# A decoder layer on one core: the feed-forward head woven into cross attention's last two steps, and the first Q rotated by VectorE

## The diff under test

The feed-forward object is now made together with cross attention's, with its buffers laid where cross attention's last steps no longer read, and its PSUM banks in another order. Its head (loads, scales, first normalisation, transposes, decoding of blocks 0 to 2, and the whole of step 0) is listed between the instructions of cross attention's last two steps, in three `..._tail` functions; GpSimd normalises the first four batches instead of VectorE, and VectorE decodes blocks 2 and 3 after step 0's sums. In linear attention's closing, the attention's first pieces are listed in another order, and the first Q is rotated by VectorE while GpSimd rotates the first K; GpSimd's constants that only later steps need are set after that. The diff, without buffers, PSUM banks and what only moved:

```diff
         steps(0, True)
+        attention.start_scalar(act)
         attention.trigonometry(act)
         with act.Fori(1, GROUPS // 2) as it:
             steps(it, False)
-        attention.start_scalar(act)
         high_o(TOTAL - 3, 1)
         attention.ctx_high(act, 0, 0)
         high_o(TOTAL - 2, 0)
+        attention.copy_k(act, 0)
         attention.x_high(act, 0)
-        attention.copy_k(act, 0)
         high_o(TOTAL - 1, 1)
         attention.copy_q(act, 0)
 
...
                     project_o(n0 + s - 4, (s - 4) % 2, wo[(s - 4) // NB])
 
         steps(0, True)
+        attention.start_tensor(pe)
         with pe.Fori(1, GROUPS // 2) as it:
             steps(it, False)
-        attention.start_tensor(pe)
         k_by_v(TOTAL - 1, 1)
         numerator(TOTAL - 2, STEPS - 2, TOTAL // 4)
         attention.turn_ctx(pe, 0, 0)
         turn_o(TOTAL - 3, 1)
         project_o(TOTAL - 4, 0, wo[1])
         numerator(TOTAL - 1, STEPS - 1, TOTAL // 4)
-        attention.turn_x(pe, 0)
         turn_o(TOTAL - 2, 0)
         project_o(TOTAL - 3, 1, wo[1])
         pe.wait_ge(attention.w_lo, 2)
         attention.project_k(pe, 0, 0)
+        attention.turn_x(pe, 0)
         turn_o(TOTAL - 1, 1)
         project_o(TOTAL - 2, 0, wo[1])
         attention.project_q(pe, 0, 0)
+        attention.project_q(pe, 0, 1)
         project_o(TOTAL - 1, 1, wo[1])
-        attention.project_q(pe, 0, 1)
 
     @block.vector
     def _(dve):
...
                     add_y(n0 + s - 4, (s - 4) % NB)
 
         steps(0, True)
+        attention.start_vector(dve)
         attention.angles(dve)
         with dve.Fori(1, GROUPS // 2) as it:
             steps(it, False)
-        attention.start_vector(dve)
-        dve.wait_ge(y_added, done(TOTAL - NB + 1))
-        attention.variances(dve, 0)
         place_kv(TOTAL - 1, 1)
         divide(TOTAL - 2, 0)
         low_o(TOTAL - 3, 1)
+        attention.ctx_low(dve, 0, 0)
         add_y(TOTAL - 4, NB - 4)
-        attention.normalise(dve, 0)
-        attention.ctx_low(dve, 0, 0)
+        dve.wait_ge(y_added, done(TOTAL - NB + 1))
+        attention.variances(dve, 0)
         divide(TOTAL - 1, 1)
         low_o(TOTAL - 2, 0)
+        attention.normalise(dve, 0)
         add_y(TOTAL - 3, NB - 3)
+        attention.copy_tables(dve, 0)
+        low_o(TOTAL - 1, 1)
         attention.x_low(dve, 0)
-        low_o(TOTAL - 1, 1)
         add_y(TOTAL - 2, NB - 2)
-        attention.copy_tables(dve, 0)
         attention.normalise(dve, 1)
+        attention.rotate_first_q(dve)
         add_y(TOTAL - 1, NB - 1)
...
+    def rotate_first_q(self, dve):
+
+        full = [P, self.H, self.HD]
+        cos = self.tables_now[:, 0:1, :].to_broadcast(full)
+        sin = self.tables_now[:, 1:2, :].rearrange("p a (f e) -> p a f e", e=2).to_broadcast([P, self.H, self.HD // 2, 2])
+        rows = self.rows["q"][:, :].rearrange("p (h e) -> p h e", h=self.H)
+        swapped = self.rows["q"][:, :].rearrange("p (h f e) -> p h f e", h=self.H, e=2)[:, :, :, ::-1]
+        by_cos, by_sin = [self.probs[0][:, 4 * i:4 * i + 4, :].rearrange("p h t -> p (h t)") for i in range(2)]
+        dve.wait_ge(self.q_copied, done(0))
+        dve.wait_ge(self.tables_copied, done(0))
+        dve.tensor_tensor(by_cos.rearrange("p (h e) -> p h e", h=self.H), rows, cos, ALU.mult)
+        dve.tensor_tensor(by_sin.rearrange("p (h f e) -> p h f e", h=self.H, e=2), swapped, sin, ALU.mult)\
+            .then_inc(self.first_parts, 1)
+        dve.wait_ge(self.first_parts, 1)
+        dve.tensor_tensor(self.rotated["q"][:, :], by_cos, by_sin, ALU.add).then_inc(self.q_rotated, 1)
...
-        LAST = range(2 + 2 * LOOPS, NB + 1)
+        LAST = range(2 + 2 * LOOPS, NB - 1)
...
-            for m in range(NB - 4, NB):
+            for m in range(NB - 4, NB - 1):
                 place_max(m, m % 2)
+            self.after.first_loads(sp)
...
             pool.wait_ge(self.linear_kv_done, linear_over)
-            invert(0)
             for i in range(2):
                 q_slots, k_slots = self.slots["q"][i], self.slots["k"][i]
-                pool.memset(q_slots[:, :, 3 * HD:self.SLOT].bitcast(F32), 0.0).then_inc(self.const_set, 1)
-                pool.memset(k_slots[:, :, 3 * HD:3 * HD + 2].bitcast(F32), -1.0).then_inc(self.const_set, 1)
-                pool.memset(k_slots[:, :, 3 * HD + 2:self.SLOT].bitcast(F32), 0.0).then_inc(self.const_set, 1)
+                pool.memset(q_slots[:, :, 3 * HD:self.SLOT].bitcast(F32), 0.0).then_inc(self.slots_set, 1)
+                pool.memset(k_slots[:, :, 3 * HD:3 * HD + 2].bitcast(F32), -1.0).then_inc(self.slots_set, 1)
+                pool.memset(k_slots[:, :, 3 * HD + 2:self.SLOT].bitcast(F32), 0.0).then_inc(self.slots_set, 1)
+            invert(0)
             self.rotate(pool, "k", 0)
             pool.wait_ge(self.linear_y_added, linear_over)
+            self.add_bias(pool, 0)
             pool.memset(self.max_turn[:, 2 * H:].bitcast(F32), 0.0).then_inc(self.const_set, 1)
             for i in range(2):
                 pool.memset(self.values[i][:, :, HD:HD + 1], 1.0).then_inc(self.const_set, 1)
                 pool.memset(self.values[i][:, :, HD + 1:32], 0.0).then_inc(self.const_set, 1)
-            pool.wait_ge(self.const_set, self.CONSTS)
-            self.rotate(pool, "q", 0)
-            self.add_bias(pool, 0)
...
             dve.tensor_copy(self.ident_r[:, :], self.ident[:, :]).then_inc(self.ident_made, 1)
+            dve.wait_ge(self.slots_set, 6)
+            for w in "qk":
+                self.fill_slots(dve, w, 0, 0)
             self.variances(dve, 1)
-            for w in "kq":
-                self.fill_slots(dve, w, 0, 0)
-            dve.wait_ge(self.const_set, self.CONSTS)
...
+    def tensor_tail(self, pe, ffn):
+
+        b = self.NB - 1
+        self.logits_t(pe, b - 1, 0, 2)
+        self.turn_out(pe, b - 1, 0)
+        self.logits(pe, b, 1, 3)
+        self.weigh_values(pe, b - 1, 0, 2)
+        self.logits_t(pe, b - 1, 0, 3)
+        ffn.turn_scales(pe)
+        self.turn_max(pe, b, False)
+        ffn.turn_x(pe, 0)
+        self.weigh_values(pe, b - 1, 0, 3)
+        ffn.turn_x(pe, 1)
+        self.turn_out(pe, b - 1, 1)
+        self.logits_t(pe, b, 1, 0)
+        ffn.turn_x(pe, 2)
+        self.turn_attn(pe, b - 1, False)
+        self.weigh_values(pe, b, 1, 0)
+        self.logits_t(pe, b, 1, 1)
+        ffn.turn_x(pe, 3)
+        self.project_out(pe, b - 1, 0)
+        ffn.turn_gate_up(pe, 0)
+        self.weigh_values(pe, b, 1, 1)
+        self.project_out(pe, b - 1, 1)
+        ffn.turn_down(pe, 0)
+        self.logits_t(pe, b, 1, 2)
+        self.turn_out(pe, b, 0)
+        ffn.start_step(pe, 0)
+        ffn.group(pe, 0, 0)
+        ffn.group(pe, 0, 1)
+        self.weigh_values(pe, b, 1, 2)
+        self.logits_t(pe, b, 1, 3)
+        self.weigh_values(pe, b, 1, 3)
+        ffn.turn_gate_up(pe, 1)
+        ffn.group(pe, 0, 2)
+        ffn.group(pe, 0, 3)
+        self.turn_out(pe, b, 1)
+        ffn.group(pe, 0, 4)
+        ffn.turn_down(pe, 1)
+        self.turn_attn(pe, b, False)
+        for q in range(5, 8):
+            ffn.group(pe, 0, q)
+        self.project_out(pe, b, 0)
+        self.project_out(pe, b, 1)
+
+    def scalar_tail(self, act, ffn):
+        b = self.NB - 1
+        self.exponential(act, b - 1, 2)
+        self.exponential(act, b - 1, 3)
+        ffn.copy_scales(act)
+        self.copy_max(act, b)
+        ffn.cast_gate_up(act, 0)
+        self.copy_out(act, b - 1, 1)
+        for t in range(2):
+            ffn.x_high(act, t)
+        self.exponential(act, b, 0)
+        ffn.x_high(act, 2)
+        self.attn_high(act, b - 1)
+        self.exponential(act, b, 1)
+        ffn.x_high(act, 3)
+        self.copy_out(act, b, 0)
+        ffn.scale_down(act, 0)
+        ffn.place_gate_up(act, 0)
+        self.exponential(act, b, 2)
+        ffn.down_high(act, 0)
+        self.exponential(act, b, 3)
+        ffn.cast_gate_up(act, 1)
+        ffn.scale_down(act, 1)
+        self.copy_out(act, b, 1)
+        for a in range(2):
+            ffn.first_group(act, 0, a)
+        ffn.place_gate_up(act, 1)
+        ffn.down_high(act, 1)
+        self.attn_high(act, b)
+        ffn.cast_gate_up(act, 2)
+        ffn.scale_down(act, 2)
+
+    def vector_tail(self, dve, ffn):
+        b = self.NB - 1
+        self.scale_heads(dve, b - 1, 0)
+        ffn.start_vector(dve)
+        self.maxima(dve, b, 3)
+        self.split_max(dve, b)
+        ffn.code(dve, 0)
+        self.scale_heads(dve, b - 1, 1)
+        for t in range(2):
+            ffn.x_low(dve, t)
+        self.attn_low(dve, b - 1)
+        for t in range(2, 4):
+            ffn.x_low(dve, t)
+        self.add_output(dve, b - 1)
+        ffn.code(dve, 1)
+        self.scale_heads(dve, b, 0)
+        ffn.down_low(dve, 0)
+        self.scale_heads(dve, b, 1)
+        for q in range(2, 5):
+            ffn.add_group(dve, 0, q)
+        self.attn_low(dve, b)
+        ffn.add_group(dve, 0, 5)
```

(120 more changed lines are left out.)

82 lines of the change are left out of this document (22 added, 60 removed).

## The program it belongs to

```python
x = x + linear_attention(layernorm(x), Wq, Wk, Wv, Wo, bo)       # 32 heads of 64; relu(q), relu(k); no softmax
x = x + cross_attention(layernorm(x), ctx, pos, Wq, Wkv, Wout, bout)
x = x + feed_forward(layernorm(x), gate_up_packed, gate_up_scales, down_packed, down_scales)

def cross_attention(x, ctx, pos, Wq, Wkv, Wout, bout):            # 32 heads of 16
    q = axial_rope((x @ Wq), pos)
    k, v = split(ctx @ Wkv)
    k = axial_rope(k, pos)
    return softmax(q @ k.T / 4) @ v @ Wout + bout

def feed_forward(x, ...):                                         # 512 -> 2 x 1408 -> 512
    gate, up = split(x @ dequant_fp4(gate_up).T)                  # 4-bit weights, fp16 scale for each 128 inputs
    y = (silu(gate) * up) @ dequant_fp4(down).T
    return y / rms(y)
```

## The kernel as it stood

| | before |
|---|---|
| time, median of 3 runs | 1684.92 us (1681.72 to 1686.03) |
| time of the profiled execution | 1682.98 us |
| span of the profiled execution | 1681.2 us |
| TensorE (PE) busy | 1576.7 us, 94% of the span |
| VectorE (DVE) busy | 832.2 us, 50% |
| ScalarE (ACT) busy | 597.2 us, 36% |
| GpSimd (POOL) busy | 467.8 us, 28% |
| mean granted TensorE clock | 0.968 of full |
| chain that ended last | PE 85%, DVE 6%, ACT 3%, issue 3%, POOL 1%, DMA 1% |

### Profiler output for the unedited kernel

One profiled execution on the slowest core, in us unless ns is written; L12 is line 12 of the kernel. 1 busy time (PEld: TensorE's weight loads), 2 busy tenths in 40 slices (PEclk: granted clock), 3 DMA queues, 4 the chain that ended last, 5 costly groups with the idle time before them and its releaser, 6 DMA issues.

```text
span 1681.2 us, 26684 instructions
## 1 busy us (share of the span) xinstructions
PE 1576.7 (94%) x9822; PEld 1246.5 (74%) x9822; DVE 832.2 (50%) x1779; ACT 597.2 (36%) x1139; POOL 467.8 (28%) x317
## 2 busy tenths in 40 slices
PE   5999999999999999999998699999999578999997
PEld 4777887778877778777886577777777456788886
DVE  5433343333323333333335666566654388677766
ACT  3322112121211221121221355555555288544453
POOL 1900303003021030030302633444242023455444
PEclk9999999999999999999999789999999689999999
DMA  4110100101001010010000000000000000000001
GB/s 157 50 51 1 51 1 1 51 1 51 1 2 51 1 51 1 1 57 1 1 1 22 20 9 9 5 8 8 7 3 3 10 12 8 1 1 26 1 26 50
DMA packets 35272, 33.97 MB, mean 20 GB/s; under 512 B 12115, under 2 KB 27490, under 8 KB 35174
## 3 DMA queue, kind: packets, MB, share of 16 engines
q1 hardware_dynamic: 35174, 32.60, 6.1%
HBM read 27.87 MB, written 4.19 MB: 19 GB/s over the span
## 4 chain that ended last, share of the span: by engine, by line
PE 85%; DVE 6%; ACT 3%; issue 3%; POOL 1%; DMA 1%; SPq 0%; DVEq 0%; POOLq 0%; ACTq 0%
PE c_ps_g L1613 8%; PE a_kv_ps L51 7%; PE a_kv_ps L52 7%; PE a_kv_ps L50 7%; PE c_ps_y L1629 6%; PE a_num_ps L376 5%; PE a_q_ps L50 4%; PE a_q_ps L51 4%; PE a_q_ps L52 4%; PE a_last_ps L51 4%; PE a_last_ps L50 4%; PE a_last_ps L52 4%; PE a_kvm_ps L367 3%; PE b_ps_x L50 2%; PE b_ps_s L750 2%
## 5 line engine op out<-in xcount | busy, mean ns | idle before, releaser
L474 DVE COPY a_kv_diag<-a_kvm_ps 64x130 f32<-64x130 f32 x256 | 74.3, 290 | 482.4 <-PE a_kvm_ps L367 480.6
L1687 DVE SCALAR_TENSOR_TENSOR c_acc<-c_ps_g,c_gu_s,c_acc 128x512 f32<-128x512 f32 x264 | 192.3, 749 | 70.1 <-ACT c_acc L1661 36.9
L298 ACT ACTIVATE a_k_rows<-a_kv_ps 128x256 f32<-128x256 f32 x128 | 49.0, 383 | 426.2 <-PE a_kv_ps L52 426.2
L1068 DVE TENSOR_REDUCE b_row_max<-b_ps_l 128x8 f32<-128x1024 f32 x64 | 78.0, 1218 | 81.9 <-PE b_ps_l L766 81.9
L496 DVE TENSOR_TENSOR x<-x,a_last_ps 128x512 f32<-128x512 f32 x128 | 88.0, 688 | 59.5 <-PE a_last_ps L52 59.5
L268 POOL TENSOR_TENSOR a_odd<-raw,ones 128x1024 fp32r<-128x1024 f32 (+1 forms) x12 | 29.2, 2463 | 278.3 <-PE a_last_ps L52 276.7
L316 ACT ACTIVATE a_q_cols<-a_q_ps 128x512 f32<-128x512 f32 x64 | 38.1, 597 | 185.5 <-PE a_q_ps L52 185.5
L50 PE MATMUL a_kv_ps<-even,a_h_colsh 128*128 128x512 f32 x256 | 102.1, 399 | 0.0
L51 PE MATMUL a_kv_ps<-even,a_h_colsh 128*128 128x512 f32 x256 | 101.6, 397 | 0.0
L52 PE MATMUL a_kv_ps<-even,a_h_colsl 128*128 128x512 f32 x256 | 101.5, 396 | 0.0
L51 PE MATMUL a_kv_ps<-a_odd,a_h_colsh 128*128 128x512 f32 x256 | 99.8, 390 | 0.0
(11 more groups left out here) (384 smaller groups left out, 4004.9 us busy)
## 6 DMA issues: line engine op xcount, KB each, us to landing
x<-in_x SPq DMA_DIRECT2D x4, 1024.0 KB, 11.0
raw<-in_L_attn_Wq SPq DMA_DIRECT2D x8, 512.0 KB, 3.8
raw<-in_L_attn_Wk SPq DMA_DIRECT2D x8, 512.0 KB, 4.8
raw<-in_L_attn_Wv SPq DMA_DIRECT2D x8, 512.0 KB, 6.2
raw<-in_L_attn_Wo SPq DMA_DIRECT2D x8, 512.0 KB, 6.9
out_x<-x SPq DMA_DIRECT2D x3, 1024.0 KB, 4.2
normed<-in_ctx SPq DMA_DIRECT2D x16, 128.0 KB, 2.1
raw<-in_L_xattn_Wq SPq DMA_DIRECT2D x1, 1024.0 KB, 5.4
```

The source lines that it names most:

```text
L474: ins = dve.tensor_copy(kv_diag[p][at, :, AUG * e:AUG * (e + 1)], kvm_ps[at, 0:PAIRS * AUG].rearrange("p (j e) -> p j e", j=PAIRS))
L1068: dve.tensor_reduce(self.row_max[:, :, 4 * c:4 * c + 4], self.ps_l[:, :, :].rearrange("p (r i) k -> p r i k", r=2), AX_X, ALU.max).then_in ...
L1687: dve.scalar_tensor_tensor(acc, self.psum("group", n, q), self.gu_s[:, a, n % self.C, k:k + 1], acc, ALU.mult, ALU.add).then_inc(self.summ ...
```

## Measured

New time over old: 0.9837, so faster.

| | before | after |
|---|---|---|
| time, median of 4 runs each | 1685.47 us (1681.72 to 1688.82) | 1658.12 us (1654.03 to 1660.54) |
| time and span of the profiled execution | 1682.98 and 1681.2 us | 1659.97 and 1658.0 us |

The ratio of after to before is 0.9837 (95% interval 0.9811 to 0.9863), so the kernel is 27.4 us faster by the medians. The engines do the same work: TensorE is busy for 1572.7 us against 1576.7, VectorE for 831.5 against 832.2, ScalarE for 596.8 against 597.2. What went is mostly idle time of TensorE, at the two seams: outside its busy time the profiled span has 1681.2 - 1576.7 = 104.5 us before and 1658.0 - 1572.7 = 85.3 us after, so 19.2 of the 23.2 us by which the spans differ.

A forecast was written before the change was run, and what follows sets the result against it. TensorE, busy for 94% of the span, was taken to wait at two seams for chains through other engines. Gains of 17 + 5 + 2 = 24 us from 1684.9 gave 1660.9, rounded to 1660 us, range 1645 to 1674 us.

The forecast's parts named there:

- The head fits into the gaps of cross attention's last two steps: Second seam: feed forward's 28.5 us of loads, normalising, decoding and step 0 fit where no engine is fully busy.
- Cross attention ends 8 us later for the weave, so step 1 comes 20 us earlier: Second seam: interleaving delays cross attention's end some 8 us; against 28.5 us removed, step 1 starts about 20 us earlier.
- VectorE's late decoding of blocks 2 and 3 costs 3 us: Feed forward, behind step 0: VectorE still has blocks 2 and 3 to decode, costing 3 us; about 17 us remain.
- Rotating Q on VectorE brings it 5 us forward, and the reordered closing gives perhaps 2 us more: First seam: VectorE rotating Q beside K on GpSimd brings it 5 us earlier; the reordered closing adds perhaps 2 us.
- The first seam is worth 7 us in all: Linear attention's closing and first Q: 5 us from VectorE's rotation plus perhaps 2 us from the reordered closing.
- The steps behind are unchanged: Feed forward after the head: later steps are unchanged and should follow in the same rhythm, with no gain counted.
- The strongest way to the other side: Both seams: chains serialise wholly, some 5 us of waits added, first seam's gain lost, 1690 us; slower by over 0.3%: 0.03.
- The loads: Start of feed forward's head: loads counted among the 28.5 us before step 1, with no size of their own.

## Review

### Why the forecast of 24 us held, and which of its steps did not

The main cause of the 27.4 us is that TensorE no longer idles through feed forward's head. With everything else as in the changed kernel and only the head listed behind cross attention again, the kernel took 1673.93 us instead of 1658.12; in ratios to the kernel before, 0.9922 against 0.9837, or 14.3 us. The first seam's half of the change adds 8.4 us (5 to 12), measured alone. The 4.7 us that are left lie between that kernel and the one with the unwoven head (0.9950 and 0.9922, with overlapping intervals): early loads, GpSimd's normalising and the placement of tiles in SBUF, which the traces price at 2.2 us. In the traces, TensorE's idle time from the next-to-last step's first transposed logits to the end of the span fell from 41.3 us to 26.5.

- **The head fits into the gaps of cross attention's last two steps.** Right. From the next-to-last step's first transposed logits to feed forward's step 1 it took 61.7 us before and 42.2 after. TensorE's idle time in that stretch fell from 23.5 to 7.2 us, its busy time only from 38.2 to 35.0 us. In another profile of the same woven code it took 39.8 us, at a higher granted clock (0.83 instead of 0.72), with 8.6 us idle: the filled gaps are there at either clock.
- **Cross attention ends 8 us later for the weave, so step 1 comes 20 us earlier.** Right in kind and size: its last product comes 41.9 us after the next-to-last step's first transposed logits instead of 32.8, so 9.2 us later, and step 1 comes 19.6 us earlier.
- **VectorE's late decoding of blocks 2 and 3 costs 3 us.** Right in size, but the cause isn't shown: TensorE waits 2.97 us for block 2 at the start of step 1, and of the 19.6 us by which step 1 comes earlier 3.6 are lost again up to the first down sums. With the block's bits cut earlier the wait is gone, but other waits for VectorE take its place, and TensorE's idle time to the end stays at 27.2 us, between the 26.5 and 28.1 us of two profiles without that. The first down sums come 16.0 us earlier against the same mark (55.2 us instead of 71.2), where 17 us were forecast; by the other profile of the woven code (52.8 us) it is 18.4 us.
- **Rotating Q on VectorE brings it 5 us forward, and the reordered closing gives perhaps 2 us more.** This step failed, in its shares. The first Q came 9.7 us earlier against the linear stage's last K-by-V product. With the first Q on GpSimd again and the rest as changed, it still came 8.4 us earlier, so VectorE's rotation made 1.3 us. Of the 6.3 us by which the first logits came earlier, it made 2.0 us and the new order 4.3. The forecast took Q's place behind K on GpSimd as given by GpSimd's pace. In fact K itself had begun late: its tables were copied at 917.98 us, behind other work in VectorE's queue, and are copied at 911.16 us in the new order. By the time Q's rows are there, GpSimd is done with K: it ends K's rotation at 915.44 us and VectorE begins Q's at 916.86, so the two engines don't even work side by side.
- **The first seam is worth 7 us in all.** Near: 8.4 us (5 to 12) alone. The 9.7 us aren't kept whole in the next rows, as the second context block's projection waits 2.81 us for VectorE, and the first logits come 6.3 us earlier. Up to the next-to-last step TensorE's idle time falls by 4.6 to 4.9 us; what the 8.4 us have beyond that may be TensorE's pace, by which profiles of the same code differ by up to 5.9 us.
- **The steps behind are unchanged.** This missed 2.2 us: the change also moved feed forward's tiles in SBUF, and the kernel before with that one thing changed ran the later steps of the third pass in 6.35 us each instead of 6.48.
- **The strongest way to the other side, the interleaved chains waiting for one another until nothing is won, for 1690 us,** didn't come: TensorE is busy for 35.0 of the 42.2 us of the woven stretch.
- **The loads.** The head's wait for its loads, 4.6 us before, looks like a term of its own. With loads early and the head not woven, the stretch was still 61.8 us, as TensorE then waited 5.56 us for normalised rows. But GpSimd made these rows, in 9.07 us for four batches, where VectorE had taken about 0.5 us for each, so what early loads with VectorE's normalising are worth stays open.

The terms add up in the trace: cross attention's next-to-last step starts 4.8 us earlier against the linear stage's end, the second seam gives 16.0 us, the passes behind 2.2 us, together 23.0 of the 23.2 us by which the profiled spans differ. That 24 us came out is in part luck: in these traces the first seam gave 4.8 us where 7 were forecast, and the placement's 2.2 us, which the forecast had at nothing, made up for it. The medians differ by more, 27.4 us; the same code varies by several us from profile to profile, as the last section shows.

### What to carry to other kernels

Where one stage ends with a thinning pipeline and the next begins with a chain through several engines, list the second chain's pieces between the first's: what counts is TensorE's idle time over both, and moving only the loads ahead may just uncover the next wait. Price the weave by the delay of the first stage's last product, and by what the second stage then still lacks when it starts (here decoded weights). A wait that is gone proves no gain: with block 2's bits cut earlier its wait of 2.97 us went, others came, and TensorE's idle time to the end was the same. When an engine seems to be late because it does two things in a row, look first at when the first of them could have begun.

### What the runs showed of the hardware

**Placement in SBUF changed TensorE's pace.** The later steps of the third pass went from 6.48 to 6.35 us with only the order of SBUF tiles, and so their addresses, changed, and not with the PSUM tiles swapped. The slow products are those with an operand in `even`, a tile that itself did not move. These are gate and up products (count, then min/median/max in ns), the first two rows from the kernel before, the last two with the SBUF order changed:

```profile
L1613 PE MATMUL c_ps_g<-even,c_w_gu x288: 388/394/505, 1370.9 to 1595.0; 128*128 128x512 f32 x144
L1613 PE MATMUL c_ps_g<-c_x_cols1h,c_w_gu x144: 387/389/497, 1462.2 to 1665.5; 128*128 128x512 f32 x144
L1613 PE MATMUL c_ps_g<-even,c_w_gu x288: 387/389/776, 1374.0 to 1598.2; 128*128 128x512 f32 x144
L1613 PE MATMUL c_ps_g<-c_x_cols1h,c_w_gu x144: 387/389/501, 1467.1 to 1668.2; 128*128 128x512 f32 x144
```

The Trainium skill, page "SBUF — State Buffer", section "SBUF: two separate sides", has it that on the engine side only the port pair shared by VectorE and GpSimd makes engines wait, and TensorE never waits on anyone; the runs here show a pace of TensorE that depends on where its operands or the other engines' tiles lie, and the measurement decides. Which pair of tiles is in each other's way wasn't tried and stays open.

**The same code takes different times, by TensorE's pace.** From the linear stage's last K-by-V product to the first transposed logits of cross attention's next-to-last step, identical code took 393.6 us in one profile (granted clock 0.93) and 388.0, 388.6 and 389.5 us in three others (0.94). TensorE was idle for 32.6 to 33.1 us in all four, and busy for 361.1 us in the first and 355.2 to 356.4 in the others. The Trainium skill, page "TensorE: Matmul & The Clock Gate", section "What's actually happening", has the clock at two levels, 1.2 and 2.4 GHz, set by how busy TensorE has been. The trace agrees in that the spacing falls by nearly half between products of the same shape: in the seam before the change, cross attention's last products start 0.43 us apart at first, behind a wait of 1.41 us for VectorE and at a granted clock of 0.50, the lower level, and 0.23 us apart at the end, behind a row of products without a wait. A term of 5 us can't be read from the times of one pair of profiles across such a stretch. It can be read from TensorE's idle time, which differed by 0.5 us among these four and by 4.4 to 4.9 us from the 37.5 us of the kernel before.
